# The second projection starts with TensorE's own chunk, three more filter taps on TensorE, and 13 keep-warm matmuls

**Profiler page.** One profiled execution on the slowest core, in us unless ns is written; L12 is line 12 of the kernel. 1 busy time (PEld: TensorE's weight loads), 2 busy tenths in 40 slices (PEclk: granted clock), 3 DMA queues, 4 the chain that ended last, 5 costly groups with the idle time before them and its releaser, 6 DMA issues.

```text
span 829.9 us, 14270 instructions
## 1 busy us (share of the span) xinstructions
PE 805.0 (97%) x5322; PEld 462.5 (56%) x5322; DVE 676.3 (81%) x1070; ACT 490.8 (59%) x729; POOL 85.9 (10%) x116
## 2 busy tenths in 40 slices
PE   7899999999999999999999999999899999999997
PEld 7444444444444444444444444456667676778665
DVE  2988888887888887888887887489898978986974
ACT  2865666566656656656656655250756675866662
POOL 3234222222211331000000000000000000000000
PEclk9999999999999999999999999999999999999999
DMA  8998998887888887889887784420837977876710
GB/s 325 301 287 292 286 285 281 275 264 224 241 256 285 273 254 237 243 273 283 263 250 235 232 245 122 158 90 26 343 131 314 346 264 281 328 263 235 274 46 26
DMA packets 123710, 199.93 MB, mean 241 GB/s; under 512 B 106768, under 2 KB 106768, under 8 KB 108560
## 3 DMA queue, kind: packets, MB, share of 16 engines
q1 hardware_dynamic: 123664, 199.32, 73.8%
HBM read 173.08 MB, written 0.52 MB: 209 GB/s over the span
## 4 chain that ended last, share of the span: by engine, by line
PE 68%; DVE 16%; ACT 5%; DMA 5%; issue 4%; SPq 1%; DVEq 0%; ACTq 0%
PE ps L1138 21%; PE ps L1108 20%; PE ps L1295 15%; PE ps L1314 9%; DVE cTl L728 4%; DMA rawN<-ctx_nat_dram 2%; DVE cNl L733 2%; ACT prob L515 2%; DVE cm L739 2%; DVE t L885 2%; DMA land<-wmats_dram 2%; ACT ph L512 1%; DVE acc L764 1%; DVE pl L750 1%; DMA wraw<-wexp_dram 1%
## 5 line engine op out<-in xcount | busy, mean ns | idle before, releaser
L1138 PE MATMUL ps<-cNh,pTh 128*128 128x512 f16 x392 | 148.6, 379 | 1.8 <-DMA pTl<-pl 1.8
L1138 PE MATMUL ps<-cNl,pTh 128*128 128x512 f16 x392 | 148.6, 379 | 0.0
L1138 PE MATMUL ps<-cNh,pTl 128*128 128x512 f16 x392 | 148.6, 379 | 0.0
L509 ACT ACTIVATE alpha<-dm 128x1 f32<-128x1 f32 x56 | 11.4, 203 | 191.8 <-DVE dm L745 191.8
L728 DVE TENSOR_TENSOR cTl<-rawT,cTh 128x896 f16<-128x896 f32 x112 | 120.6, 1119 | 4.2 <-ACT cTh L496 4.2
L733 DVE TENSOR_TENSOR cNl<-rawN,cNh 128x1024 f16<-128x1024 f32 x112 | 123.3, 1103 | 0.1
L750 DVE TENSOR_TENSOR pl<-prob,ph 128x896 f16<-128x896 f32 x56 | 61.4, 1096 | 71.8 <-ACT prob L515 71.8
L838 DVE SCALAR_TENSOR_TENSOR wl<-wraw,wh 128x2048 f16<-128x2048 f32 (+1 forms) x53 | 118.5, 2242 | 0.1
L583 ACT ACTIVATE wh<-wraw 128x2048 f16<-128x2048 f32 x52 | 98.7, 1904 | 11.8 <-PE ps L1138 9.9
L496 ACT ACTIVATE cTh<-rawT 128x896 f16<-128x896 f32 x112 | 99.7, 944 | 1.7 <-DMA rawT<-ctx_t_dram 1.7
L500 ACT ACTIVATE cNh<-rawN 128x1024 f16<-128x1024 f32 x112 | 99.7, 942 | 1.3 <-PE ps L1138 0.9
(11 more groups left out here) (218 smaller groups left out, 1223.4 us busy)
## 6 DMA issues: line engine op xcount, KB each, us to landing
wraw<-wexp_dram SPq DMA_DIRECT2D x60, 1024.0 KB, 5.7
rawT<-ctx_t_dram SPq DMA_DIRECT2D x28, 1792.0 KB, 7.4
rawN<-ctx_nat_dram SPq DMA_DIRECT2D x28, 1792.0 KB, 12.0
land<-wmats_dram SPq DMA_DIRECT2D x8, 512.0 KB, 12.8
wts<-wmats_dram SPq DMA_DIRECT2D x2, 1024.0 KB, 9.1
pTh<-ph SPq DMA_TRANSPOSE x56, 3.0
pTl<-pl SPq DMA_TRANSPOSE x56, 3.1
rawN<-x_dram SPq DMA_DIRECT2D x2, 256.0 KB, 2.8
```

The lines of the kernel that those rows point to most:

```text
L1138: last = mm(psO[:, b, :], p[:, t, b * P:(b + 1) * P], k[:, par, t], start=(t == 0 and p is pTh and k is cNh), stop=(t == KT - 1 and p is pTl))
```

**Starting point.**

| What | Value |
|---|---|
| time, median of 3 runs | 831.89 us (829.9 to 832.25) |
| the profiled execution: its own time, its span | 831.7 us, 829.9 us |
| busy over the span: PE, DVE, ACT, POOL | 805.0, 676.3, 490.8, 85.9 us |
| chain that ended last, by engine | PE 68%, DVE 16%, ACT 5%, DMA 5%, issue 4% |
| wait of PE for the first low half of the projection (L1247 on L895) | 0.87 us |
| wait of PE for the routing's choice (L1325 on L967) | 1.1 us |
| wait of PE for the norm ahead of the first expert (L1085 on L723) | 1.91 us |

**Task.**

```python
def _L0_attn_ref(input_data, W1, W2, bias, embeddings_table):
    et = embeddings_table.at[0].set(0.0)
    x_c = jnp.transpose(input_data, (0, 2, 1))
    w = jnp.transpose(et)[:, None, ::-1]
    h_hatt = jax.lax.conv_general_dilated(x_c, w, window_strides=(1,), padding=[(M - 1, 0)], dimension_numbers=('NCH', 'OIH', 'NCH'), feature_group_count=Dn)
    h_hatt = jnp.transpose(h_hatt, (0, 2, 1))
    return input_data @ W1 + h_hatt @ W2 + bias

x = x + _L0_xattn_ref(ctx_1024, ctx_1024, _layernorm(x, axis=-1), ...)
x = x + _L0_attn_ref(_layernorm(x, axis=-1), ...)
x = x + _L0_ffn_ref(_layernorm(x, axis=-1), ...)
```

**Change tried.** Taps 5 to 7 of chunk 2 go from VectorE to TensorE: 36 tap-chunks there, 44 on VectorE. The projection takes the chunks in the order 3, 0, 2, 1, and ScalarE and VectorE make the halves in that order; VectorE adds TensorE's part of chunk 2 ahead of its own last tap. The keep-warm matmuls (a product of the identity with itself into an unused bank) between the projection and the transposes become 13, from 6. The scratch tile `picked` moves into `rest`, space that the attention used.

```diff
-SPLIT_TAP = 8
+SPLIT_TAP = 5
 PE_TAPS = [(3, j) for j in range(1, TAPS)] + [(2, j) for j in range(SPLIT_TAP, TAPS)]
-PAIRED = 17
+PAIRED = 18
...
-        picked = sb("picked", [P, TB, NE, NE], F32)
...
+        picked = rest[:, 0:TB * NE * NE].rearrange("p (b r k) -> p b r k", r=NE, k=NE)
...
+            act.wait_ge(s_pe, 15)
+            nc.scalar.activation(t1h[:, 3], ps[:, 6, 0:TOK], ACT.Copy, scale=1.0 / WSC).then_inc(s_hth, 1)
             act.wait_ge(s_zero, SUMMED[0])
             nc.scalar.activation(t1h[:, 0], t1[:, 0], ACT.Copy).then_inc(s_hth, 1)
-            act.wait_ge(s_pe, 15)
-            nc.scalar.activation(t1h[:, 3], ps[:, 6, 0:TOK], ACT.Copy, scale=1.0 / WSC).then_inc(s_hth, 1)
-            act.wait_ge(s_zero, SUMMED[1])
+            act.wait_ge(s_zero, len(DVE_TAPS) + 1)
+            nc.scalar.activation(t1h[:, 2], t1[:, 2], ACT.Copy).then_inc(s_hth, 1)
+            act.wait_ge(s_zero, len(DVE_TAPS) + 2)
             nc.scalar.activation(t1h[:, 1], t1[:, 1], ACT.Copy).then_inc(s_hth, 1)
-            act.wait_ge(s_zero, len(DVE_TAPS) + 2)
-            nc.scalar.activation(t1h[:, 2], t1[:, 2], ACT.Copy).then_inc(s_hth, 1)
...
-            for n in range(4, ends + 3):
+            for n in range(4, pairs):
                 tap(n)
-            summed_lo(0, 1)
-            for n in range(ends + 3, ends + 5):
+            summed_lo(3, 1)
+            for n in range(pairs, ends + 1):
                 tap(n)
-            summed_lo(3, 2)
-            for n in range(ends + 5, len(DVE_TAPS)):
+            summed_lo(0, 2)
+            for n in range(ends + 1, len(DVE_TAPS) - 1):
                 tap(n)
             dve.wait_ge(s_pe, 16)
-            dve.wait_ge(s_zero, len(DVE_TAPS) + 1)
+            dve.wait_ge(s_zero, tap_done[2])
             V.scalar_tensor_tensor(t1[:, 2], ps[:, 7, 0:TOK], 1.0 / WSC, t1[:, 2], ALU.mult, ALU.add)\
                 .then_inc(s_zero, 1)
-            summed_lo(1, 3)
-            summed_lo(2, 4)
+            dve.wait_ge(s_zero, tap_done[1])
+            c, j = DVE_TAPS[-1]
+            V.scalar_tensor_tensor(t1[:, c], xpad[:, c, TAPS - 1 - j:TAPS - 1 - j + TOK], table_sb[:, c, j:j + 1],
+                                   t1[:, c], ALU.mult, ALU.add).then_inc(s_zero, 1)
+            summed_lo(2, 3)
+            summed_lo(1, 4)
...
-            for n, c in enumerate((0, 3, 1, 2)):
+            for n, c in enumerate((3, 0, 2, 1)):
...
-                    last = mm(ps[:, 2 + b, :], lo, of(3, c)[0], start=False, stop=(c == 2))
-                    if c == 2:
+                    last = mm(ps[:, 2 + b, :], lo, of(3, c)[0], start=False, stop=(c == 1))
+                    if c == 1:
                         last.then_inc(s_pe, 1)
-            keep_warm(6, 5)
+            keep_warm(13, 5)
             transpose_rows(6, acc, s_norm, 2 * TB)
```

**Outcome.** About level: a run takes 0.24% less time than it did.

| | before | after |
|---|---|---|
| time, median of 12 runs each | 831.49 us (829.9 to 832.81) | 830.09 us (828.77 to 831.88) |
| ratio after to before, 95% interval | | 0.9976 (0.9966 to 0.9986) |
| span of the profiled execution | 829.9 us | 828.3 us |

The kernel became faster by 0.24% (0.14 to 0.34), clear of the noise: 2.0 us by the ratio, 1.4 us between the medians, 1.6 us between the two profiled spans. The spans can be cut into stages, which is sharper than the times, because executions differ by a microsecond or two ahead of the change: the first filter tap on TensorE started between 561.17 and 564.02 us in the eight profiles of this document.

What follows compares the result with a forecast made beforehand. The prediction took chunk 0's low half, queued behind VectorE's taps, to hold the projection and so the norm, weight loads and routing. A gain of 1.06 us, with nothing from the keep-warm matmuls, gave 830.8 us, range 829.0 to 832.4.

Steps and rivals of the forecast that it cites:

- The sum of the projection: Second projection after the filter: starts at 573.67 without the gap, 24 matmuls 0.216 us apart, last near 578.64; gain 1.06 us.
- The shift of all that lies behind: Behind the projection: its end sets layer norm, weight piece 5's buffer and the chain to routing, so an earlier end shifts everything.
- The keep-warm matmuls, clock and waiting: Between projection and transposes: 13 take 3.25 of 3.41 us, delay nothing, lift the 0.66 clock; TensorE's microsecond becomes waiting.
- The step that missed: TensorE behind the keep-warm matmuls: another microsecond gained there turns into waiting for the routing, which hangs on weight loads and VectorE.
- The way to the other side: Before the first expert's matmuls: 2.4 us wait drops the clock, 4 us at half rate costs 2 us, 832.8 us; slower 0.08.

**Why the prediction was right, and which step missed.**

**The main cause.** Three filter taps moved from VectorE, which was late, to TensorE, which had time to spare. From the first tap on TensorE to the norm the kernel before needs 17.64 us and the changed one 16.58, a gain of 1.06 us. With the taps put back, and the new chunk order and the 13 keep-warm matmuls kept, the stage took 17.67 us; with the moved taps and the old order it took 16.62. So the taps make this gain and the order makes next to none (0.04 us).

**The sum of the projection** (1.06 us: 24 matmuls without a gap from the end of the taps) was right, and by the steps that were named: a tap costs 0.40 us on VectorE (11.96 / 30 in the new trace), taps leave TensorE's queue about a microsecond later (573.60), the last projection matmul starts at 578.57 (578.64 was forecast), the last low half ends at 576.65 (576.7). But the prediction tied the closed gap to chunk 3 coming first. That wasn't needed, as the old order closed it too once the taps had moved, nor was it enough: started early without the moved taps, the projection waits 1.88 us in its middle.

**The shift of all that lies behind** was right: the norm, the load that it releases and the routing came sooner, and from the routing's choice to the end all eight profiled kernels need 226.06 to 226.20 us.

**The keep-warm matmuls, clock and waiting.** The prediction said that 13 of them fit into the wait for the norm (they took 3.06 us and left 0.35 of the wait; 3.25 was forecast), that the granted clock behind it stays up (1.00 from 584 to 588 us, was 0.66) and that the microsecond this gives TensorE turns into waiting for the routing's choice. This held: that wait grew from 1.1 to 1.74 us. It grew less than the forecast 2.4 us, partly because the choice itself came 1.58 us sooner and not 1.06. And the clock is worth nothing on the path here: in two kernels where 14 tiny matmuls took the place of the extra keep-warm work, the clock fell to 0.57, and from the norm to the routing's choice 23.78 and 23.77 us passed, no more than the 23.77 to 23.90 us of four kernels with the clock at 1.00 and 13 keep-warm matmuls. The Trainium skill ("TensorE: Matmul & The Clock Gate", section "HAM oscillation — how this bites in real kernels") counts half of the throttled time as extra wall time. For TensorE's own matmuls the trace agrees: the 48 matmuls that open the first expert took 6.93 us in the kernel before (585.20 to 592.13), at a granted clock of 0.75 (half of the stretch at 0.50); at the changed kernel's pace, four started every 0.436 us, they need 5.23 us. The difference of 1.7 us is 0.25 times 6.93. The opening as a whole got shorter by 1.10 us only (to 5.83, 584.07 to 589.90), as the changed kernel waits within it for the rest. For the kernel's time the trace doesn't agree: this stage waits for weights and VectorE.

**The step that missed** is the one by which all that the 13 keep-warm matmuls gain turns into waiting, so that they were priced at nothing. From norm to choice the changed kernel is 0.45 us shorter (23.90 against 24.35), and the forecast had no term for it. As instructions, not as work, they move one 16 KB instruction load out of the weight loads. In the six profiled kernels where it came ahead of the norm's end, piece 0 of the second expert (its first weight load) landed 6.8 to 7.0 us after its issue; in the two where it came behind, 8.5 and 8.2 us. In the kernel before, ScalarE waited 0.37 us for that piece, and its work on it (the split into halves) started 0.76 us behind the start of the activation (`sil`) ahead of it; in the changed kernel 0.28 us behind. That is 0.48 us, all of the 0.45. Up to that activation the two kernels need as long, 12.63 and 12.66 us from the norm's first addition, though the clock fell in one of them alone. 14 tiny matmuls alone, put into the kernel before, shortened the stage from 24.35 to 23.77 us. That the instruction load is what delays the weights is read from this pairing; no run moved it alone. The late load doesn't always cost so much: with the moved taps and 6 keep-warm matmuls it took 8.2 us, and the stage 24.01, as the split started 0.40 us behind the activation.

**The total.** 1.06 + 0.45 us, with 0.07 from ahead of the change, is 1.58 us of the 1.6 between the spans. The interval of the times, 0.14% to 0.34% or 1.2 to 2.8 us, holds it. But the split into 1.06 and 0.45 us rests on the profiles: by the times of the partial kernels neither part stands out from the noise (the moved taps and the new order with 6 keep-warm matmuls took 0.9989 of the time before, 0.9975 to 1.0003), and the second isn't seen at all (the kernel before with 13 keep-warm matmuls alone took 1.0011, 0.9996 to 1.0026; with the new order as well 1.0009, 0.9992 to 1.0027). The time of 830.09 us lay 0.7 us below the forecast 830.8. About 0.4 us of that is the start of the sum, 831.89 us by three runs where twelve gave 831.49; the rest is the gain, 1.40 us between the medians where 1.06 was forecast. The missing 0.45 us didn't show because the range, 829.0 to 832.4 us, was wide enough for it.

**The way to the other side**, a fall of the clock in the longer wait for the routing, didn't happen: the wait was 1.74 us, not 2.4, and the clock behind it, from 604 to 608 us, was 1.00.

**What to carry to other kernels.**

Where two engines share a loop and a third step takes the chunks in turn, find whose last chunk comes last: here, handing work to the engine that waits moved the end, while another order of the chunks only moved the gap. Price a kept clock by the wait that ends the stage; where that was a load and another engine, as here, it was worth nothing. And when a harmless change of TensorE's program moves a load that it has nothing to do with, look for an instruction load among the weight loads.

**What the runs showed of the hardware.**

- Instruction loads are counted on the same 16 DMA engines as the data. One of 16 KB held one of them for about 0.88 us, and a weight piece of 1 MB that was in flight landed about 1.4 us later (8.2 and 8.5 us, against 6.8 to 7.0), although the queues moved as many bytes (3.16 MB in the 9 us behind the norm before, 3.19 MB after). 28 more instructions on TensorE (7 keep-warm matmuls, or 14 tiny ones, each with its weight load) brought it forward from 5 to 6 us behind the norm's end to 1 to 2 us ahead of it; in the four kernels with 13 keep-warm matmuls it started 2.4 to 2.6 us behind the first of them. The Trainium skill states ("Runtime: NRT & Kernel Launch", section "Instruction fetch mechanics") that an engine's instructions come in blocks of 16 KiB on a DMA queue that its sequencer drives; the traces agree, with one packet of 16 KB. The same section of the Trainium skill calls the cost of crossing a block "mostly hidden"; for TensorE it was, whose matmuls show no wait there, and for the weights in flight it wasn't. The Trainium skill ("DMA: Bandwidth & Descriptors", section "Queues, rings and completion order") says that a copy is spread over up to 16 DMA engines, each of which takes turns between its queues, and this would make one delayed engine the last of 16; no run here shows the single engines' shares. Why 0.88 us on one engine cost 1.4 us at the landing is open.
- The clock's fall isn't fixed by the wait ahead of it, nor by the kernel. With the same wait of 1.91 us ahead of the transposes it fell to 0.66 in the kernel before and stayed at 1.00 in the changed kernel with 6 keep-warm matmuls, and the mean granted clock of 35 executions of the kernel before ran from 0.992 to 0.998. In the changed kernel with 6 the granted clock over the first 30 us was 0.94, where the kernel before had 1.00, and the first tap came at 564.02 instead of 561.83 us. Where the clock fell ahead of the change, in three of the eight profiles, all that follows came 1.5 to 2.2 us later; this is as large as the effect, and the reason to compare by stages.
